# Gated slot attention with a channel-mixing layer on eight cores: key blocks turned by a transfer, the residual added by a transfer

### Which function is being tuned?

```python
def reference(x, Wq, Wk, Wv, Wf, g_norm_w, Wo, W_r, W_k, W_v, mu_r, mu_k):
    xn = layernorm(x)
    # attention with 64 slots, 4 heads of 256 features
    q, k, v = swish(xn @ Wq), swish(xn @ Wk), xn @ Wv
    f = log_sigmoid(xn @ Wf) / 8
    s = 1 - exp(f)
    for t in range(T):                      # state hk: 256 x 64, hv: 64 x 256
        hk = hk * exp(f_t) + outer(k_t, s_t)
        p = softmax((q_t / 16) @ hk)
        hv = hv * exp(f_t) + outer(s_t, v_t)
        o_t = p @ hv
    attn = rms_norm(o) * g_norm_w @ Wo
    # channel mixing
    xp = shift_by_one_token(xn)
    r = sigmoid((mu_r * xn + (1 - mu_r) * xp) @ W_r.T)
    h = square(relu((mu_k * xn + (1 - mu_k) * xp) @ W_k.T))
    return x + attn + r * (h @ W_v.T)
```

### What does the change do?

The keys of a whole stage are turned by one transposing transfer from `k_sb` to `kT`, issued by SyncE; TensorE's transposes and ScalarE's copies of them are gone. The second load of x and GpSimd's addition are replaced: VectorE writes the gated channel mixing straight into F, and a transfer issued by GpSimd adds x to it. In VectorE's order the decay of the key state (the product with `lbc` and the bf16 copy) becomes a function of its own and stands later, after the value state or after `mask_b`. The output weight `wo` is loaded once the first stage's `letc` has landed.

```diff
@@ buffers
-        tmp = [sb("tmp0", [128, 512], F32), sb("tmp1", [128, 512], F32)]
-        kT = [sb("kT0", [128, 1024], BF16), sb("kT1", [128, 1024], BF16)]
+        kT = sb("kT", [128, 2048], BF16)
@@ SyncE
-            def load_F(c):
-                j = c % 2
-                w.wait_ge(S["d_out%d" % j], 16 * (c // 2))
-                e.dma_start(out=F_sb[j][:], in_=x_d[c * 128:(c + 1) * 128, :]).then_inc(S["d_F%d" % j], 16)
...
             load_x(1)
-            w.wait_ge(S["d_wkt"], 16)
-            load_F(0)
-            load_F(1)
+            def keys_by_token(s):
+                w.wait_ge(S["s_k"], 4 * s + 4)
+                w.wait_ge(S["t_hk"], 2 * s)
+                e.dma_start_transpose(out=kT[:].rearrange("p (n f) -> p n f", n=16), in_=k_sb[:]
+                                      ).then_inc(S["d_kT"], 16)
+
             for s in range(NS):
+                keys_by_token(s)
                 if s + 2 < NS:
                     load_x(s + 2)
                 last_gates(s)
                 if s > 0:
                     store(2 * s - 2)
                     store(2 * s - 1)
-                    load_F(2 * s)
-                    load_F(2 * s + 1)
@@ GpSimd
-            def add_ffn(s, g):
-                j, h2 = g // 2, g % 2
-                n = 4 * s + g
-                f = F_sb[j][:, h2 * 512:(h2 + 1) * 512]
-                w.wait_ge(S["v_vf"], n + 1)
-                w.wait_ge(S["d_F%d" % j], 16 * (s + 1))
-                e.tensor_tensor(out=f, in0=f, in1=tmp[n % 2][:], op=ALU.add).then_inc(S["g_F"], 1)
+            def add_x(c):
+                j = c % 2
+                w.wait_ge(S["v_vf"], 2 * c + 2)
+                e.dma_start(out=F_sb[j][:], in_=x_d[c * 128:(c + 1) * 128, :], accum_op=ALU.add
+                            ).then_inc(S["d_F%d" % j], 16)
...
-            for nm in ("wk", "wrt", "wf", "wv", "wkt", "wvt", "wo"):
+            for nm in ("wk", "wrt", "wf", "wv", "wkt", "wvt"):
                 load_w(nm)
             for s in range(NS):
                 if s + 1 < NS:
                     normalize(s + 1)
+                if s == 0:
+                    w.wait_ge(S["d_letc"], 16)
+                    load_w("wo")
                 for g in range(4):
                     square(s, g)
-                for g in range(4):
-                    add_ffn(s, g)
+                add_x(2 * s)
+                add_x(2 * s + 1)
@@ TensorE
-            def keys_by_token(c):
...
-                for i in range(8):
-                    m = e.transpose(out=pT[:, i * 128:(i + 1) * 128],
-                                    in_=k_sb[:, i * 256 + j * 128:i * 256 + j * 128 + 128],
-                                    identity=identb[:])
-                m.then_inc(S["t_kT"], 1)
...
             def updates(c):
                 s, j = c // 2, c % 2
-                w.wait_ge(S["s_kT"], c + 1)
+                w.wait_ge(S["d_kT"], 16 * (s + 1))
...
                 v(s, 1)
-                keys_by_token(c0)
...
                     wo(c0 - 1, 1)
-                keys_by_token(c1)
                 kf(s, 0)
@@ VectorE
             def key_state(c):
-                s, j = c // 2, c % 2
                 w.wait_ge(S["t_hk"], c + 1)
                 w.wait_ge(S["v_Hbf"], c)
                 e.tensor_tensor(out=G[:], in0=pO[0][:], in1=G[:], op=ALU.add).then_inc(S["v_G"], 1)
+
+            def key_decay(c):
+                s, j = c // 2, c % 2
                 w.wait_ge(S["v_G"], c + 1)
                 w.wait_ge(S["d_lbc"], 16 * (s + 1))
...
             def gated_ffn(s, g):
...
-                w.wait_ge(S["g_F"], n - 1)
-                e.scalar_tensor_tensor(out=tmp[n % 2][:], in0=t_r[:, g * 512:(g + 1) * 512], scalar=1.0,
+                w.wait_ge(S["d_out%d" % (g // 2)], 16 * s)
+                e.scalar_tensor_tensor(out=F_sb[g // 2][:, g % 2 * 512:g % 2 * 512 + 512], in0=t_r[:, g * 512:(g + 1) * 512], scalar=1.0,
...
             def add_attention(c, h2):
...
-                w.wait_ge(S["g_F"], 2 * c + h2 + 1)
+                w.wait_ge(S["d_F%d" % j], 16 * (c // 2 + 1))
...
                     key_state(c0 - 1)
                     value_state(c0 - 1)
+                    key_decay(c0 - 1)
...
                 gated_ffn(s, 0)
                 mask_b(c0)
+                key_decay(c0)
                 gated_ffn(s, 1)
@@ ScalarE
             def k(s, g):
                 w.wait_ge(S["t_k"], 4 * s + g + 1)
-                w.wait_ge(S["t_kT"], 2 * s)
+                w.wait_ge(S["t_A"], 2 * s)
+                w.wait_ge(S["d_kT"], 16 * s)
...
-            def keys_by_token(c):
-                w.wait_ge(S["t_kT"], c + 1)
-                w.wait_ge(S["t_hk"], c - 1)
-                e.copy(out=kT[c % 2][:], in_=pT[:]).then_inc(S["s_kT"], 1)
...
-                keys_by_token(c0)
...
-                keys_by_token(c1)
```

More of the change, by code:

```diff
@@ L21 @@
     "d_const", "d_x0", "d_x1", "d_F0", "d_F1", "d_out0", "d_out1",
-    "d_row", "d_lbc", "d_letc",
+    "d_row", "d_lbc", "d_letc", "d_kT",
     "d_wq", "d_wk", "d_wrt", "d_wf", "d_wv", "d_wkt", "d_wvt", "d_wo",
@@ L48 @@
     "s_seq", "s_rstd", "s_q", "s_k", "s_r", "s_v", "s_kf", "s_ocp", "s_ssq", "s_rms",
-    "s_e", "s_l", "s_lam", "s_gate", "s_kT", "s_oT", "s_sme", "s_xT",
-    "g_xn", "g_kact", "g_F",
+    "s_e", "s_l", "s_lam", "s_gate", "s_oT", "s_sme", "s_xT",
+    "g_xn", "g_kact",
     "t_q", "t_k", "t_r", "t_v", "t_kf", "t_vf", "t_wo", "t_f", "t_d",
-    "t_A", "t_kT", "t_ST", "t_lg", "t_hk", "t_hv", "t_PtT", "t_B", "t_o", "t_oT", "t_xT",
+    "t_A", "t_ST", "t_lg", "t_hk", "t_hv", "t_PtT", "t_B", "t_o", "t_oT", "t_xT",
 )
@@ L401, in scores, with slots_by_slot @@
                 m.then_inc(S["t_A"], 1)
-            def keys_by_token(c):
-                s, j = c // 2, c % 2
+            def slots_by_slot(s):
                 if s > 0:
-                    w.wait_ge(S["s_oT"], 2 * (s - 1) + j + 1)
-                elif j == 0:
+                    w.wait_ge(S["s_oT"], 2 * s)
+                else:
                     w.wait_ge(S["s_xT"], 2)
-                else:
-                    w.wait_ge(S["s_kT"], 1)
-                for i in range(8):
-                    m = e.transpose(out=pT[:, i * 128:(i + 1) * 128],
-                                    in_=k_sb[:, i * 256 + j * 128:i * 256 + j * 128 + 128],
-                                    identity=identb[:])
-                m.then_inc(S["t_kT"], 1)
-            def slots_by_slot(s):
-                w.wait_ge(S["s_kT"], 2 * s + 2)
                 w.wait_ge(S["v_Sp"], s + 1)
@@ L453, in updates @@
                         m = e.matmul(out=pO[0][:, (ii * 4 + h) * 64:(ii * 4 + h) * 64 + 64],
-                                     lhsT=kT[j][:, (2 * h + ii) * 128:(2 * h + ii) * 128 + 128],
+                                     lhsT=kT[:, (4 * h + 2 * ii + j) * 128:(4 * h + 2 * ii + j) * 128 + 128],
                                      rhs=Sp[:, j * 256 + h * 64:j * 256 + h * 64 + 64],
@@ L512, in out_by_feature @@
                     w.wait_ge(S["v_PtT"], 2 * c + 4)
-                elif s + 1 < NS:
-                    w.wait_ge(S["s_kT"], c + 2)
                 else:
```

### What did one profiled run look like?

How to read it: one execution, slowest core, us unless ns; L and a number is a source line. 1 busy time by engine, 2 the same in 40 slices (tenths; PEclk the granted TensorE clock), 3 DMA queues, 4 the chain that set the end, 5 groups by cost and what they waited for, 6 DMA issues and landing times.

```text
span 1075.0 us, 21512 instructions; the slowest of 8 cores (1073.0 to 1075.0 us)
## 1 busy us (share of the span) xinstructions
PE 966.3 (90%) x7648; PEld 652.3 (61%) x7648; DVE 600.9 (56%) x1293; ACT 484.5 (45%) x945; POOL 208.9 (19%) x172
## 2 busy tenths in 40 slices
PE   0663699999999999999999999999999999999984
PEld 0533366767576666767576666767576676757552
DVE  2311474757466574757566475847557465847453
ACT  1222254455545454554545454554545444554522
POOL 2011102122131303122131302122131202113030
PEclk9978799999999999999999999999999999999996
DMA  9999304040221304030121304031120304011020
GB/s 150 180 164 205 48 1 129 2 124 6 59 71 39 91 1 128 2 110 20 50 80 31 99 1 129 1 90 40 41 89 13 116 2 128 2 50 41 1 89 40
DMA packets 33895, 71.51 MB, mean 67 GB/s; under 512 B 10992, under 2 KB 12272, under 8 KB 33792
## 3 DMA queue, kind: packets, MB, share of 16 engines
q1 hardware_dynamic: 25472, 54.94, 17.1%
q0 software_dynamic: 8320, 15.20, 9.5%
HBM read 68.53 MB, written 16.81 MB: 79 GB/s over the span
## 4 chain that ended last, share of the span: by engine, by line
PE 76%; issue 7%; DVE 7%; DMA 6%; ACT 3%; POOL 1%; DVEq 0%; SPq 0%; ACTq 0%; POOLq 0%
PE pD L327 38%; PE pD L315 27%; DMA wkt_sb<-wkt 3%; DVE o_bf L728 2%; DVE Pt L636 2%; ACT L999 2%; PE pT L518 2%; DMA lamrow<-lam 2%; PE pO L500 1%; PE pO L503 1%; PE pT L531 1%; PE pT L412 1%; DVE tmp L795 1%; DMA lbc<-lamrow 1%; PE pL L440 1%
## 5 line engine op out<-in xcount | busy, mean ns | idle before, releaser
L327 PE MATMUL pD<-wv_sb,xnT 128*128 128x512 bf16 x512 | 124.5, 388 | 5.7 <-DMA wv_sb<-wv 5.7
L267 POOL TENSOR_SCALAR xn_bf<-xb,negm,lnr 128x1024 bf16<-128x1024 f32 x32 | 53.6, 1681 | 382.1 <-ACT lnr L908 382.0
L315 PE MATMUL pD<-xnT,wk_sb 128*128 128x256 bf16 x1024 | 119.6, 274 | 4.7 <-DMA wk_sb<-wk 4.7
L315 PE MATMUL pD<-xnT,wq_sb 128*128 128x256 bf16 x1024 | 121.9, 274 | 1.7 <-DMA wq_sb<-wq 1.7
L315 PE MATMUL pD<-xk,wkt_sb 128*128 128x256 bf16 x1024 | 119.8, 273 | 3.7 <-DMA wkt_sb<-wkt 3.7
L327 PE MATMUL pD<-wrt_sb,xr 128*128 128x512 bf16 x512 | 115.0, 383 | 7.6 <-DMA wrt_sb<-wrt 7.6
L327 PE MATMUL pD<-wo_sb,oT 128*128 128x512 bf16 x512 | 117.5, 383 | 2.8 <-ACT oT L1006 2.8
L275 POOL TENSOR_TENSOR kact<-krelu 128x512 bf16<-128x512 bf16 x64 | 66.8, 1044 | 271.5 <-ACT krelu L947 271.5
L327 PE MATMUL pD<-wvt_sb,kact 128*128 128x512 bf16 x512 | 118.8, 380 | 0.0
L315 PEld LDWEIGHTS pD<-xnT,wk_sb 128*128 128x128 bf16 x1024 | 100.4, 98 | 19.1 <-issue 4.9
L315 PEld LDWEIGHTS pD<-xnT,wq_sb 128*128 128x128 bf16 x1024 | 99.3, 98 | 18.8 <-issue 1.9
(11 more groups left out here) (105 smaller groups left out, 1395.8 us busy)
## 6 DMA issues: line engine op xcount, KB each, us to landing
xb<-x SPq DMA_DIRECT2D x32, 512.0 KB, 4.1
F<-x SPq DMA_DIRECT2D x32, 512.0 KB, 5.1
out<-F SPq DMA_DIRECT2D x32, 512.0 KB, 5.3
lbc<-lamrow SPq DMA_DIRECT2D x16, 256.0 KB, 4.8
wq_sb<-wq POOLq DMA_DIRECT2D x1, 2048.0 KB, 24.9
wk_sb<-wk POOLq DMA_DIRECT2D x1, 2048.0 KB, 25.1
wrt_sb<-wrt POOLq DMA_DIRECT2D x1, 2048.0 KB, 40.5
wv_sb<-wv POOLq DMA_DIRECT2D x1, 2048.0 KB, 33.0
```

Source lines behind the costliest of these rows:

```text
L267: e.tensor_scalar(out=xn_bf[:, j * 1024:(j + 1) * 1024], in0=xb[j][:], scalar1=negm[:, j:j + 1], scalar2=lnr[:, j:j + 1], op0=ALU.add, op1 ...
L315: m = e.matmul(out=bank[:, t2 * 256:(t2 + 1) * 256], lhsT=wt[:, d * 1024 + (2 * g + t2) * 128:d * 1024 + (2 * g + t2) * 128 + 128], rhs=sr ...
L327: m = e.matmul(out=bank[:], lhsT=src(d), rhs=wt[:, d * 1024 + h2 * 512:d * 1024 + h2 * 512 + 512], start=(d == 0), stop=(d == 7))
```

### How long did it take before?

| | |
|---|---|
| time, median of three runs | 1078.52 us (1078.43 to 1079.47) |
| the profiled execution's own time | 1076.58 us |
| its span, slowest core (all: 1073.0 to 1075.0) | 1075.0 us |
| TensorE busy (matmul) | 966.3 us, 90% |
| VectorE busy | 600.9 us, 56% |
| ScalarE busy | 484.5 us, 45% |
| GpSimd busy | 208.9 us, 19% |
| granted TensorE clock, mean of a core | 0.971 to 0.973 |

### Did it help?

The edit saved 2.6% of the run time.

The changed kernel takes 1052.01 us (median of four runs, 1051.27 to 1052.42) against 1078.77 us of the kernel before beside it: a ratio of 0.9736, 95% interval 0.9697 to 0.9776, or 26.8 us less. The prediction was 1047 us, between 1028 and 1070 us. The profiled execution took 1052.24 us, with a span of 1050.7 us, 24.3 us less than the span before.

What follows compares the result with a forecast made beforehand. The prediction took TensorE's order of work as the bound in the sixteen stages and the transfers in the first stage. Gains of 13 + 5 + 13 = 31 us gave 1047 us, range 1028 to 1070 us.

Steps and rivals of the forecast that it cites:

- The transposes on TensorE: Key transposes in the stages: eight hold TensorE 0.45 us, 32 chunks make 14.4 us; 13 us counted as gain.
- The transfer fits into the gap: Transposing transfer of 512 KB may start at the last key tile's writing, more than 20 us before its first read.
- The strongest way to a slower kernel: Transposing transfer over 30 us, each key update waiting some 5 us: 80 us in sixteen stages, about 1128 us; slower: chance 0.11.
- The wait at the stage border: TensorE waits 0.43 us for Pt beside GpSimd's addition; without it, 16 times 0.3 us, about 5 us gained.
- The moved decay: The key state's decay, later in VectorE's order, fills idle time of VectorE; no separate gain counted in the stages.
- The accumulating transfers: Transfers adding x to F have most of half a stage before VectorE reads F; no cost, except perhaps at the end.
- The first stage: Two small transfers, 16.63 and 10.00 us on the chain, get quicker without wo and F loads; half of 26.6 us, 13 us.

### Why was the prediction right on the whole and wrong on the first stage?

The measured 1052.01 us lies inside the range of 1028 to 1070 us, 5 us above the forecast of 1047 us; of the 31 us forecast, 26.8 us came. The main cause of the gain is that TensorE's order of work in a stage became shorter by two blocks of key transposes and one wait: a stage went from 60.82 to 59.33 us, 22.4 of the 24.3 us by which the profiled span fell. That the sum came out so near is partly luck: the stages gave 22.4 us where 13 + 5 = 18 us had been counted, the first stage 1.5 us where 13 us had.

- **The transposes on TensorE (forecast 13 us): right.** They were in line with the dense products, 0.45 us for eight. With the keys turned on TensorE and copied by ScalarE again, a stage took 60.22 us, 0.89 us more than in the changed kernel: 13.4 us in 15 stages.
- **The transfer fits into the gap (forecast: yes): right in the stages.** It landed 4.4 us after its issue and was read 27 us after it. The strongest way to a slower kernel that the prediction named, a transfer of over 30 us in every stage, did not come; only the first one was that long, 31.4 us, behind the bulk loads of the weights.
- **The wait at the stage border (forecast 5 us): right in kind, a little small.** Pt (VectorE's product of the softmax weights with the gates, which TensorE transposes there) went from 1.16 to 0.43 us, and TensorE went from the value update to the transposes of Pt in 0.34 us instead of 0.84 us: 0.50 us a stage, 7.5 us in 15 stages, where 0.3 us had been counted. That an addition on GpSimd does this is shown: with such additions put back, into a tile that nobody reads, Pt took 0.99 us and a stage 60.07 us, 0.74 us more, 0.27 us of it at the border and 0.42 us at the moved decay. These additions were shorter, 1.04 instead of 1.26 us; that the old ones made up the whole 0.50 us is read from the trace of the kernel before and was not run. 0.90 and 0.50 us make 1.40 us, the difference of most stages; the mean of 1.49 us also holds a few longer stages of the kernel before.
- **The moved decay (forecast: fills idle time): right.** With the decay put back alone a stage took 59.51 us, 0.18 us more, all of it in three stages in which Pt then met a square on GpSimd and took 1.26 us.
- **The accumulating transfers (forecast: nothing): right.** VectorE's addition of the attention's output to F waited for TensorE alone, as before.
- **The first stage (forecast 13 us): wrong, 1.5 us** (2.5 us as the mean of the eight cores). The step that failed is the one that took half of the 26.6 us of the two small transfers (`lamrow` and `lbc`) as gain. They did get quicker: `lbc` landed at 104.9 instead of 114.7 us. But the prediction counted what left the chain and priced nothing of what came in its place. Two things came. The new transposing transfer entered the DMA engines while they were full of weights, and the next load of x, which no longer waited for wkt, followed it; wkt landed at 97.7 instead of 85.8 us, GpSimd issued the load of wvt at 69.9 instead of 60.4 us, and wvt landed at 111.4 instead of 104.7 us. With the keys turned on TensorE, without that transfer, wkt landed at 89.6 us and wvt at 104.3 us; with the transfer and the load of x held until wkt had landed, wkt came at 85.8 us and wvt at 97.7 us. So the transfer in front of the weights is the larger part of the cause; the rest, 2.6 us of the landing of wkt as a mean of the cores, is most likely the load of x, which was not tested alone.

  And the new wait for `letc` ahead of the load of wo stood in GpSimd's order ahead of the first stage's squares; they then ran beside the halving of wvt, which took 6.5 us instead of 2.5 us. With the squares ahead of that wait the halving took 3.7 us (2.7 us as the mean of the cores), and with wo loaded right behind wvt, without that wait, 2.5 us. The later landing of wvt and the longer halving make 6.7 + 4.0 = 10.7 us; with the 1.5 us gained that is 12.2 us, near the 13 us forecast. This is an estimate from these landings: no run took both away.

The later load of wo, the part of the change that the first-stage gain had leaned on, was worth nothing that shows in the time: with wo right behind wvt again the kernel took 1051.24 us, a ratio to the kernel before of 0.9744 (0.9723 to 0.9765) against 0.9736 (0.9697 to 0.9776), and `lbc` landed at 105.0 us, as in the changed kernel. With wo held back wvt was some 3 us less in flight, and the wait that this needed gave them back in the halving. What made `lbc` land sooner lies in `lamrow`, the transfer ahead of it: 16.6 us in flight before, 4.8 us after, while `lbc` itself took 10.0 and 9.2 us. Before, two loads of F and two of x were issued by SyncE within the 2.1 us ahead of `lamrow`, and the last two landed at 102.4 and 105.6 us, `lamrow` at 104.6 us. In the changed kernel the two loads of x had landed by 89.5 us, before `lamrow` was issued. With the transposing transfer and the two loads of x right ahead of it, but no loads of F, it took 5.8 us, and with wo in flight beside it 5.4 us. So wo did not hold it, and the two loads of F most likely did; no run put those back alone, so this is argued, not shown.

### What carries over to other kernels?

Where one engine works through a fixed list at over 90%, what leaves that list comes off the time at its distance between starts, here 0.45 us for eight transposes, and a side engine's operation can hold the list back without waiting for anything itself: look at an instruction that takes longer at one place than at another, and at what runs beside it. In a stage that is bound by loads, list everything in flight before and after, and price a new transfer there by what is in flight beside it and what it will hold back, not by its length in the quiet stages. A wait put into an engine's order holds everything behind it, so put it after the work that does not need it.

### What did the runs show of the hardware?

A VectorE instruction can stand still while GpSimd computes and, by the traces of two experiments below, while it issues a transfer. The view of the tile wvt_sb of the changed kernel (ns min/median/max), and then that of the kernel with wo right behind wvt, where no GpSimd work ran beside the halving:

```profile
L795 DVE TENSOR_SCALAR wvt_sb<-wvt_sb x4: 678/678/4681, 111.5 to 117.3; 128x2048 bf16<-128x2048 bf16 x4
```

```profile
L792 DVE TENSOR_SCALAR wvt_sb<-wvt_sb x4: 684/686/694, 113.3 to 115.1; 128x2048 bf16<-128x2048 bf16 x4
```

One of four equal instructions took 4.68 us beside four squares on GpSimd in a row, 4.02 us. It stood for all four and not for one: in each of the five kernels in which the halving met the four squares, its first instruction ended 0.56 us after the last square, though it had begun between 0.74 us before and 0.43 us after the first one. The Trainium skill (SBUF — State Buffer, section "SBUF: two separate sides") says that the two engines share one pair of ports as an exclusive lock, for VectorE instructions in a two-port mode or with two inputs in SBUF, and that the one that starts first has it for its whole instruction while the other blocks fully. This trace agrees with the full block, with 4.68 us against 0.68 us. As the halving began 0.10 us before the first square (111.51 and 111.61 us), by that rule GpSimd's issue of the load of wo, which had begun at 110.68 us, must have held it first. Two other kernels bear this out. In the kernel with the keys turned by TensorE the halving began 0.74 us before the first square, longer than one of its instructions takes alone, and still stood:

```profile
104.17 0.91 POOL L248 DMA_DIRECT2D wo_sb<-wo  x1 [31.18 <-DMA letc<-lamrow]
104.37 7.13 DVE L803 TENSOR_SCALAR wvt_sb<-wvt_sb 128x2048 bf16<-128x2048 bf16 x4 [3.24 <-DMA wvt_sb<-wvt]
105.11 4.02 POOL L264 TENSOR_TENSOR kact<-krelu 128x512 bf16<-128x512 bf16 x4
```

And in the kernel with the squares ahead of wo one halving instruction took 1.06 us with nothing but that issue beside it. An addition with one input in PSUM was not held: in the changed kernel the key state's addition to G ran beside a square in 15 stages and took 0.68 us each time.

A transposing transfer of 128 x 2048 bf16 from SBUF to SBUF landed in 4.4 us when the engines were quiet, and a plain load of 512 KB of x in 4.3 us. The Trainium skill (Advanced Engine Details and Errata, section "X-Bar Transpose (TRN2)") says that such transfers are as fast as regular ones on this chip; the runs agree for the quiet stages. Beside the weight loads it took 31.4 us, and its issue held SyncE for 14.4 us.

The accumulating transfer of 512 KB into F landed in 5.6 us, the plain one before in 5.1 us; GpSimd spent 0.87 us on its issue where an addition of half that size had taken 1.27 us.
